# GpSimd's arithmetic on VectorE and a reordered prologue in a fused Perceiver block

### What is the reference?

```python
x = x + xattn(layernorm(x), ctx)   # x 256x512, ctx 25088x512, f32
#   qp = q @ Wq.T + bq ; kp = ctx @ Wk.T + bk          (both 128 wide)
#   z = sigmoid(qp @ kp.T / sqrt(128))                 (256 x 25088, no softmax)
#   out = z @ (ctx @ Wv.T + bv)
x = x + attn(layernorm(x))         # 16 causal heads, low-rank k/v, rotary part
x = x + ffn(layernorm(x))          # top-1 of 8 experts: (relu(g)^2 * u) @ wd
```

### What was edited?

All subtracts and sums of GpSimd (`wkl`, `zacc`, the low parts of wu, wg, wd) go to VectorE; GpSimd keeps its memsets. The prologue loads x and the first transposed tile in halves and wk on ScalarE's queue, computes the first norm's statistics for both halves in one set of operations (no longer by `layernorm`), splits the first two tiles in halves, and makes qph and qpl straight from PSUM. In the loop's first turn the second block's keys stand ahead of the first block's scores. The late weight loads go from ScalarE's to SyncE's queue, and the wg split stands behind the second norm.

```diff
+        DX = [dma("sync", x_s[:, r, :], xr[:, r, :], f"dx{r}") for r in range(2)]
+        DWK = dma("scalar", wk_s[:], wkt, "dwk")
...
+        HALF = (slice(0, TILE // 2), slice(TILE // 2, TILE))
+        T0 = [dma("sync", rawt[0][:, n], ctxt[0][:, n], f"dt0{'ab'[k]}") for k, n in enumerate(HALF)]
...
+        mv = st[:, 12:16].rearrange("p (r k) -> p r k", r=2)
+        for r in range(2):
+            m = put("vector", lambda e, r=r: e.bn_stats(st[:, 6 * r:6 * r + 6], x_s[:, r, :]), [DX[r]], "ln")
+            m = put("vector", lambda e, r=r: e.bn_aggr(mv[:, r, :], st[:, 6 * r:6 * r + 6]), [m], "ln")
+        m = put("vector", lambda e: e.tensor_scalar(stat(16), mv[:, :, 1], EPS, None, ALU.add), [m], "ln")
+        m = put("scalar", lambda e: e.activation(stat(18), stat(16), ACT.Sqrt), [m], "lnq")
...
+        WK = put("vector", lambda e: e.tensor_tensor(wkl[:], wk_s[:], wkh[:], ALU.subtract), [WKH], "wkl")
+        for k in range(2):
+            half_h(0, k, T0[k])
+        half_l(0, 0, T0[0])
+        hm = [put("scalar", lambda e: e.activation(hT[:, :, 0:P], tp[0], ACT.Copy, scale=2.0), [hm[0]], "lne_a"),
+              put("vector", lambda e: e.tensor_scalar(hT[:, :, P:T], tp[1], 2.0, None, ALU.mult), [hm[1]], "lne_v")]
+        half_l(0, 1, T0[1])
...
-            ZA[b] = put("gpsimd", lambda e: e.tensor_tensor(zacc[:], zacc[:], zf[:], ALU.add),
+            ZA[b] = put("vector", lambda e: e.tensor_tensor(zacc[:], zacc[:], zf[:], ALU.add),
...
+        m = put("scalar", lambda e: e.activation(qph[:], bank(6)[:, 0:T], ACT.Identity, bias=bqk_s[:, 0:1]), [m, DBK], "qph")
+        QP = put("vector", lambda e: e.scalar_tensor_tensor(
+            out=qpl[:], in0=bank(6)[:, 0:T], scalar=bqk_s[:, 0:1], in1=qph[:], op0=ALU.add, op1=ALU.subtract), [m], "qpl")
         keys(0, (2,))
+        half_h(1, 0, t_ld[1])
+        put("scalar", lambda e: e.activation(sq[0:1, 6:7], sq[0:1, 0:1], ACT.Sigmoid), [SQ0], "sgw")
+        key_parts(0)
+        half_h(1, 1, t_ld[1])
+        half_l(1, 0, t_ld[1])
+        half_l(1, 1, t_ld[1])
...
+        def parts_of(raw_w, hi, lo, marks, tag, eng="vector"):
...
-                yield put("gpsimd", lambda e, n=n: e.tensor_tensor(l_[:, n], r_[:, n], h_[:, n], ALU.subtract), [m],
+                yield put(eng, lambda e, n=n: e.tensor_tensor(l_[:, n], r_[:, n], h_[:, n], ALU.subtract), [m],
...
-                    LATE = dma("scalar", dst, src, "dlate")
+                    LATE = dma("sync", dst, src, "dlate")
...
+            if i == 1:
+                keys(1)
+                scores(0)
+            elif i <= NB:
                 scores(i - 1)
...
-        for WGP in parts_of(wg_s, wgh, wgl, [DWG], "wg"):
-            pass
...
         hm = layernorm(x1, rows1, 6, psfree=YT)
+        for WGP in parts_of(wg_s, wgh, wgl, [DWG], "wg"):
+            pass
```

More of the change, by code:

```diff
@@ L122, in program @@
         wkl = sm("wkl", [P, 512], F32R)
-        qp = sm("qp", [P, T])
         qph = sm("qph", [P, T], F32R)
@@ L169, in program @@
         xr = x.rearrange("a (r p) d -> p (a r) d", p=P)
-        dma("sync", x_s[:], xr, "dx")
-        DX = ("dx", 16)
+        DX = [dma("sync", x_s[:, r, :], xr[:, r, :], f"dx{r}") for r in range(2)]
+        DWK = dma("scalar", wk_s[:], wkt, "dwk")
         DID = dma("scalar", id_s[:], ident, "did")
@@ L185, in load_n @@
             n_ld[b] = dma("sync", rawn[b % 2][:], ctn[b], f"dn{b % 2}", n_rd.get(b - 2, ()))
-        load_t(0)
-        DWK = dma("sync", wk_s[:], wkt, "dwk")
+        HALF = (slice(0, TILE // 2), slice(TILE // 2, TILE))
+        T0 = [dma("sync", rawt[0][:, n], ctxt[0][:, n], f"dt0{'ab'[k]}") for k, n in enumerate(HALF)]
         load_t(1)
@@ L191, in program, with layernorm @@
         load_n(1)
-        def layernorm(src, rows, psb, psfree=(), beside=None, parts=None, together=False):
+        def layernorm(src, rows, psb, psfree=(), parts=None):
             marks = []
@@ L221, in layernorm @@
             ]
-            turns = [(k, r) for k in range(len(steps)) for r in range(2)] if together else \
-                [(k, r) for r in range(2) for k in range(len(steps))]
+            turns = [(k, r) for r in range(2) for k in range(len(steps))]
             for k, r in turns:
@@ L232, in layernorm @@
                 f.append(m)
-            if beside:
-                beside()
             for r in range(2):
@@ L250, in program, with split_t @@
         Th, Tl, Nh, Nl, KP, KPH, KPL, S, ZF, ZH, ZL, AV, ZA = ({} for _ in range(13))
-        def split_t(b, parts="hl"):
+        def split_t(b):
             before = [KP[k] for k in (b - 2,) if k in KP]
[L254 to L258, removed]
+            Th[b] = put("scalar", lambda e: e.activation(th[b % 2][:], rawt[b % 2][:], ACT.Copy),
+                        [t_ld[b]] + before, "th")
             Tl[b] = put("vector", lambda e: e.tensor_tensor(tl[b % 2][:], rawt[b % 2][:], th[b % 2][:], ALU.subtract),
@@ L263, in split_t, with half_h @@
                 load_t(b + 2)
[L265 to L275, removed]
+        def half_h(b, k, ld):
+            Th[b, k] = Th[b] = put("scalar", lambda e: e.activation(th[b][:, HALF[k]], rawt[b][:, HALF[k]], ACT.Copy),
+                                   [ld], "th")
@@ L276, in program, with half_l @@
+        def half_l(b, k, ld):
+            Tl[b, k] = Tl[b] = put("vector", lambda e: e.tensor_tensor(
+                tl[b][:, HALF[k]], rawt[b][:, HALF[k]], th[b][:, HALF[k]], ALU.subtract), [ld, Th[b, k]], "tl")
+            t_rd[b] = [Th[b], Tl[b]]
+            if k == 1:
+                load_t(b + 2)
         Z0 = put("gpsimd", lambda e: e.memset(zacc[:], 0.0), (), "pz")
         ONE = put("gpsimd", lambda e: e.memset(one_s[:], 1.0), (), "pz")
+        SQ0 = put("vector", lambda e: e.memset(sq[:], 1.0), (), "sq0")
@@ new lines, in program, with stat @@
+        WARM = [put("scalar", lambda e: e.activation(sq[0:1, 1:2], sq[0:1, 0:1], ACT.Sqrt), [SQ0], "lnw")]
+        WKH = put("scalar", lambda e: e.activation(wkh[:], wk_s[:], ACT.Copy), [DWK], "wkh")
+        def stat(k, n=2):
+            return st[:, k:k + n]
+        mv = st[:, 12:16].rearrange("p (r k) -> p r k", r=2)
+        m = None
+        for r in range(2):
+            m = put("vector", lambda e, r=r: e.bn_stats(st[:, 6 * r:6 * r + 6], x_s[:, r, :]), [DX[r]], "ln")
+            m = put("vector", lambda e, r=r: e.bn_aggr(mv[:, r, :], st[:, 6 * r:6 * r + 6]), [m], "ln")
@@ new lines, in program @@
+        m = put("vector", lambda e: e.tensor_scalar(stat(16), mv[:, :, 1], EPS, None, ALU.add), [m], "ln")
+        m = put("scalar", lambda e: e.activation(stat(18), stat(16), ACT.Sqrt), [m], "lnq")
+        m = put("vector", lambda e: e.reciprocal(stat(20), stat(18)), [m], "ln")
+        m = put("vector", lambda e: e.tensor_tensor(stat(22), stat(16), stat(20), ALU.mult), [m], "ln")
+        m = put("vector", lambda e: e.tensor_tensor(stat(24), stat(22), stat(18), ALU.add), [m], "ln")
+        m = put("vector", lambda e: e.reciprocal(stat(26), stat(24)), [m], "ln")
@@ new lines, in program @@
+        hm = []
+        for r in range(2):
+            h = put("vector", lambda e, r=r: e.tensor_scalar(h_s[:, r, :], x_s[:, r, :], mv[:, r, 0:1], stat(26 + r, 1),
+                                                             ALU.subtract, ALU.mult), [m], "lnh")
+            for k in range(4):
+                f = put("tensor", lambda e, r=r, k=k: e.transpose(bank(6 + r)[:, k * P:(k + 1) * P],
+                                                                  h_s[:, r, k * P:(k + 1) * P], id_s[:]),
+                        [h, DID], "lnt" if k == 3 else None)
+            hm.append(f)
@@ new lines, in program @@
+        WK = put("vector", lambda e: e.tensor_tensor(wkl[:], wk_s[:], wkh[:], ALU.subtract), [WKH], "wkl")
+        for k in range(2):
+            half_h(0, k, T0[k])
+        half_l(0, 0, T0[0])
+        tp = [bank(6 + r).rearrange("p (c n) -> p c n", c=4) for r in range(2)]
+        hm = [put("scalar", lambda e: e.activation(hT[:, :, 0:P], tp[0], ACT.Copy, scale=2.0), [hm[0]], "lne_a"),
+              put("vector", lambda e: e.tensor_scalar(hT[:, :, P:T], tp[1], 2.0, None, ALU.mult), [hm[1]], "lne_v")]
@@ L293, in keys @@
                 for c in range(4):
-                    wait = [WKH, Th[b]] + [KPL[k] for k in (b - 2,) if k in KPL] if i == 0 else \
-                        [WK] if i == 1 else [Tl[b]]
+                    tH, tL = Th.get((b, c // 2), Th[b]), Tl.get((b, c // 2), Tl[b])
+                    wait = [WKH, tH] + [KPL[k] for k in (b - 2,) if k in KPL] if i == 0 else \
+                        [WK] if i == 1 else [tL]
                     KP[b] = put("tensor", lambda e, w=w, t=t, c=c, i=i: e.matmul(
@@ L347, in program @@
         QP_PE = m
-        m = put("vector", lambda e: e.tensor_scalar(qp[:], bank(6)[:, 0:T], bqk_s[:, 0:1], None, ALU.add), [m, DBK], "qpv")
-        m = put("vector", lambda e: e.tensor_copy(qph[:], qp[:]), [m], "qpv")
```

(27 more changed lines are left out.)

### What does the profiler show before the change?

The page is one execution under the profiler, slowest core; times in us unless marked ns, Lnnn a source line. Parts: engine busy times, 40 slices in busy tenths (PEclk is TensorE's granted clock), DMA queues, the critical chain, the costliest instruction groups (busy, mean ns, idle before and its releaser), DMA issues.

```text
span 618.7 us, 7574 instructions
## 1 busy us (share of the span) xinstructions
PE 585.1 (95%) x3008; PEld 492.3 (80%) x3008; DVE 496.0 (80%) x403; ACT 372.7 (60%) x433; POOL 216.5 (35%) x71
## 2 busy tenths in 40 slices
PE   4799999999999999999999999999999959997797
PEld 3688888888888888888888888888888727784696
DVE  4898898988989889898898898988988485874344
ACT  4857666676676766767667676576764544564321
POOL 2244243342433424334243342442433891003300
PEclk9899999999999999999999999999999987999899
DMA  8497576886756656556565575665745300000000
GB/s 348 176 376 293 214 282 270 296 296 211 279 204 222 226 193 261 204 205 238 192 250 207 202 245 200 236 211 202 253 151 203 137 0 2 0 1 2 0 1 35
DMA packets 17810, 116.36 MB, mean 188 GB/s; under 512 B 2224, under 2 KB 2672, under 8 KB 4336
## 3 DMA queue, kind: packets, MB, share of 16 engines
q1 hardware_dynamic: 15104, 108.27, 47.3%
q10 hardware_dynamic: 2672, 7.61, 3.6%
HBM read 115.35 MB, written 0.52 MB: 187 GB/s over the span
## 4 chain that ended last, share of the span: by engine, by line
PE 89%; DVE 6%; ACT 2%; issue 1%; DMA 1%; POOL 0%; SPq 0%; DVEq 0%
PE ps L338 43%; PE ps L296 22%; PE ps L313 12%; PE ps L619 4%; PE ps L644 2%; PE ps L571 2%; PE ps L522 1%; DMA rawt<-in_ctxt 1%; PE ps L452 1%; PE ps L552 1%; PE ps L596 1%; PE ps L437 1%; ACT w L536 1%; DVE h_s L219 1%; DVE st L214 0%
## 5 line engine op out<-in xcount | busy, mean ns | idle before, releaser
L329 POOL TENSOR_TENSOR zacc<-zacc,zf 128x1024 f32<-128x1024 f32 x49 | 176.0, 3592 | 296.0 <-ACT zf L323 296.0
L281 ACT ACTIVATE nh<-rawn 128x2048 fp32r<-128x2048 f32 x49 | 93.8, 1915 | 143.1 <-PE ps L338 143.1
L328 DVE TENSOR_TENSOR zl<-zf,zh 128x1024 fp32r<-128x1024 f32 x49 | 167.3, 3415 | 1.3 <-ACT zh L327 1.3
L283 DVE TENSOR_TENSOR nl<-rawn,nh 128x2048 fp32r<-128x2048 f32 x49 | 112.3, 2292 | 54.4 <-ACT nh L281 54.4
L338 PE MATMUL ps<-nh,zh 128*128 128x512 f32 x392 | 152.6, 389 | 0.0
L338 PE MATMUL ps<-nl,zh 128*128 128x512 f32 x392 | 152.5, 389 | 0.0
L338 PE MATMUL ps<-nh,zl 128*128 128x512 f32 x392 | 152.5, 389 | 0.0
L259 DVE TENSOR_TENSOR tl<-rawt,th 128x2048 fp32r<-128x2048 f32 x49 | 111.5, 2275 | 0.9 <-ACT th L255 0.9
L255 ACT ACTIVATE th<-rawt 128x2048 fp32r<-128x2048 f32 x49 | 93.4, 1907 | 1.6 <-DMA rawt<-in_ctxt 1.6
L338 PEld LDWEIGHTS ps<-nh,zl 128*128 128x128 f32 x392 | 73.6, 188 | 15.3
L338 PEld LDWEIGHTS ps<-nl,zh 128*128 128x128 f32 x392 | 73.6, 188 | 15.2
(11 more groups left out here) (143 smaller groups left out, 674.0 us busy)
## 6 DMA issues: line engine op xcount, KB each, us to landing
rawt<-in_ctxt SPq DMA_DIRECT2D x49, 1024.0 KB, 4.8
rawn<-in_ctxn SPq DMA_DIRECT2D x49, 1024.0 KB, 4.9
wd_s<-in_wd ACTq DMA_DIRECT2D x2, 1024.0 KB, 5.8
wu_s<-in_wu SPq DMA_DIRECT2D x1, 2048.0 KB, 7.5
wg_s<-in_wg SPq DMA_DIRECT2D x1, 2048.0 KB, 7.7
wv_s<-in_wvt ACTq DMA_DIRECT2D x1, 1024.0 KB, 9.8
wq_s<-in_wq ACTq DMA_DIRECT2D x1, 1024.0 KB, 5.6
wo_s<-in_wo ACTq DMA_DIRECT2D x1, 1024.0 KB, 5.8
```

The source lines that it names most:

```text
L281: Nh[b] = put("scalar", lambda e: e.activation(nh[b % 2][:], rawn[b % 2][:], ACT.Copy), [n_ld[b]] + [AV[k] for k in (b - 2,) if k in AV], ...
L283: Nl[b] = put("vector", lambda e: e.tensor_tensor(nl[b % 2][:], rawn[b % 2][:], nh[b % 2][:], ALU.subtract), [n_ld[b], Nh[b]] + [AV[k] for ...
L328: ZL[b] = put("vector", lambda e: e.tensor_tensor(zl[b % 2][:], zf[:], zh[b % 2][:], ALU.subtract), [ZH[b]] + av, "zl")
L329: ZA[b] = put("gpsimd", lambda e: e.tensor_tensor(zacc[:], zacc[:], zf[:], ALU.add), [ZF[b], Z0] + ([ZA[b - 1]] if b else []), "za")
```

### How long did it take before?

| what | value |
|---|---|
| the profiled execution's span (timed: 621.0 us) | 618.7 us |
| busy, whole span: PE, DVE, ACT, POOL | 585.1, 496.0, 372.7, 216.5 us |
| zl (DVE, 128x1024, beside the GpSimd sum), 100 to 250 us, mean | 3436 ns |
| tl (DVE, 128x2048), same stretch, mean | 2275 ns |
| zacc sum (POOL, 128x1024), same stretch, mean | 3599 ns |
| ck projection behind the second norm (PE L452, 8 instructions) | 3.75 us |
| q projection (PE L452, 32 instructions, same shape) | 7.07 us |

### What was predicted before the run?

TensorE, busy 150.00 of 150 us in the loop, was taken to set the 49 blocks' pace, so the gain lay behind the loop. The sum was 621.0 - 4.5 - 1.2 = 615.3 us, range 612.0 to 618.8.

### What happened to the run time?

Change in run time: -0.28%.

The changed kernel takes 621.12 us (median of 20 runs, 620.17 to 622.43), beside 623.48 us of the kernel before in the same session; the ratio is 0.9972, 95% interval 0.996 to 0.9984. So it is 0.3% faster, clear of noise but small. Most of the 20 runs of before lie in two groups, near 621.1 and near 623.8 us; what parts them is not known. The profiled execution of before (span 618.7 us) and the 621.0 us from which the forecast counts belong to the lower group, so the two traces differ by +0.3 us where the medians differ by -2.4 us. The forecast, 615.3 us, was missed by 5.8 us.

What follows compares the result with a forecast made beforehand.

Steps and rivals of the forecast that it cites:

- The prologue: Ahead of the first values matmul: start at about 31.3 us against 31.11, so 0 us, give or take 1.5.
- The removed subtract: In the prologue: the GpSimd piece of 2.94 us leaves the path, norm and first splits end some 3 us earlier.
- The new orders: In the prologue: second block's keys and splits before first scores, zl and zacc sum (1.14 us each) before second kpl.
- The way to a slower end: Prologue: longer VectorE queue and pause hold first values back 6 us or more, clock falls; about 622 us, slower 0.03.
- Behind the loop: Second norm and h_s without GpSimd's arithmetic: 2.1 + 1.6 + 0.8 = 4.5 us gained, all on the chain.
- The clock behind the second norm: Projection of 16 instructions, 5.95 us: a shorter wait may keep the clock up, saving 2.4 us; half counted, 1.2.
- The loop: In the 49 blocks: VectorE gets lighter, zl and moved sum about 1.14 us each, block no shorter: 0 us.

### Why was the prediction wrong?

The forecast was 615.3 us, a gain of 5.7; the kernel takes 621.12 us. The main cause is two new orders of work ahead of the first values product: on TensorE the second block's keys stand ahead of the first block's scores, and on ScalarE a table load and a copy of the second tile stand ahead of the first block's kph (kph and kpl are the high and low part of a block's keys). They start the first values 4.4 us later (35.53 us in place of 31.11) and so, in the traces, cancel the 4.4 us won behind the loop. The traces differ by +0.3 us where -5.7 was forecast: 4.4 us of that miss lie ahead of the first values, 1.3 behind the loop and 0.3 in the rest. With both orders undone and all else of the change kept, the first values start at 31.37 us and the kernel takes 616.23 us.

- The prologue, forecast "0 us, give or take 1.5": wrong, and the step that decided the miss; it came to +4.4 us. Two of its terms were mis-sized, the removed subtract and the new orders.
- The removed subtract: that of wkl on GpSimd, 2.94 us on the chain of waits, was to leave the path and bring the norm and the first splits some 3 us forward. TensorE had stood only 0.94 us for it, as it had other keys to do meanwhile (TensorE's timeline in the kernel before; in brackets the idle time before and what ended it):

```profile
12.86 1.20 PE L296 MATMUL ps<-th,wkl 128*128 128x512 f32 x4 [0.94 <-POOL wkl L272]
```

- With that subtract on VectorE the query projection ended at 14.82 us instead of 15.79, 1 us sooner. The norm was no faster either: its transposes began at 8.23 us instead of 8.07.
- The new orders: their cost was taken to be about paid for by those 3 us; no working of the forecast 31.3 us for the first values is given. ScalarE put a halved copy of the second tile and a table load of 1.28 us between qph (the query's high part) and the first kph, which started at 17.78 us instead of 16.75; in the kernel before that copy had run whole at 11.21 us, ahead of the query projection. TensorE ran the second block's keys, which wait for both halves of the copy, ahead of the first scores. The first scores start at 23.41 us, in place of 18.32, partly because ten of these keys took 4.06 us behind a pause of 2.30 us, with a granted clock of 0.50 from 20 to 22 us.
- What the orders cost one by one: with the first scores alone put back ahead of the second keys the first values start at 33.21 us and the kernel takes 619.63 us; with the first kph also ahead of the halved copies and the table load, 31.37 us and 616.23 us. That is the time with the whole old prologue (616.24 us; the ratios to the kernel before, 0.9884 and 0.9903, agree within their intervals), so halved loads and splits and the norm in one set cost nothing that these runs show, and bring nothing.
- The way to a slower end that the prediction named, the second kpl queued behind the first block's zl and the moved sum, with TensorE pausing and its clock falling, is in the trace (4.88 us of pause, then 2.90 us for 12 scores instead of 1.43). Taken away alone it brings nothing: with that kpl put ahead of the queue the pause fell to 0.78 us and the kernel took 621.14 us, since TensorE then stood 2.93 us for the third tile's copy, which on ScalarE follows the first scores' sigmoid and splits.
- Behind the loop, forecast -4.5 us for the norm without GpSimd's arithmetic: the size was right, and so was the mechanism, but for one part. The stretch from the last values to the first rotary product fell from 25.19 to 20.81 us. With the wg split alone put back on GpSimd and ahead of the norm it was 25.11 us and the kernel took 626.4 us. The operations of 2.33 and 2.15 us had stood beside that split and take 0.23 and 0.56 us now. The hanging of 1.36 us had not: it stood beside GpSimd's memset of vz, which had come late behind the wu split.
- The clock behind the second norm, forecast -1.2 us: did not come. The 16 instructions of the projection took 6.37 us, where 5.95 had been measured before and 3.5 is what the later query projection (32 in 7.07 us, at granted clock 1.00) gives for 16. TensorE still stands between the last value projection and the second half's transposes, as the windows of the changed kernel show (stretch and its length, busy, granted clock, DMA share, GB/s):

```profile
508.00:510.00 2.00, 0.00 (x0) 1.00 0.00 0
510.00:512.00 2.00, 0.89 (x4) 0.67 0.00 0
512.00:514.00 2.00, 1.87 (x5) 0.50 0.00 0
```

The pause had been 6.43 us and is 2.78 us now, but the clock still falls to 0.50 behind it. In the other kernels with the same norm the projection took 5.14 to 5.97 us, so single profiles differ by about 1 us in this stretch.

- The loop, forecast 0: right, 462.26 us before and 462.18 us after. TensorE is busy without a gap, and VectorE's sum and zl together (1.22 + 1.23 us) take less than the 3.44 us that zl alone took beside GpSimd.

### What carries over to other kernels?

In this kernel the loop is full on one engine and takes 462.2 us whenever it starts, so the prologue is worth the time at which the last stage, the values, first starts. Here that followed the chain through the slow engines (scores, sigmoid, splits) and the clock that TensorE's pauses left behind. In such a pipeline put the work that opens this chain first in every queue, and table loads and copies for later blocks behind it: undoing two such orders moved a few lines and was worth 4.9 us of 621.

A piece on the chain of waits is not what its removal gains: the subtract of 2.94 us had held TensorE for 0.94 us. Look for what the waiting engine would do next.

Before moving work from GpSimd to VectorE, look for VectorE operations of one shape with two durations. The difference, less the moved work's own time, is what VectorE gets back; in the loop that made VectorE less busy (116.36 us in place of 132.45) and the kernel no faster, and behind the loop, where VectorE was on the path, it gave 4.4 us.

### What was not expected of the hardware?

- Loading x in halves did not bring its first half in early: the statistics began at 4.60 us, against 4.79 us with one load, and the second half's followed without a wait. The copy of the first tile's second half began at 9.25 us, when its load was in, where the whole tile had been in at 7.37. The order of the first loads changed, too, and no run parts the two.
- A pause of TensorE cost more than itself: behind 4.88 us in the changed kernel, and behind 3.51 us with the scores put ahead of the keys, 12 scores took 2.90 us instead of 1.43; behind 1.61 us with the old prologue they took 1.66 us. With both orders undone the second block's scores took 2.00 us behind 2.60 us.
- Taking the pause ahead of the second scores away moved it one stage on and saved nothing (621.14 against 621.12 us).
- A GpSimd memset held a VectorE operation, but not every one: in the kernel before, beside the memset of vz, the 128x512 h_s product took 1.47 us instead of 0.55, and a 128x1 operation with all operands in SBUF kept its 0.23 us.
